# Two Transformer passes in one kernel: each engine's order of work written out over two tiles

### Which function is being tuned?

```python
def _L0_ffn_ref(x, Wqkv, q_scale, k_scale, Wo, ln_g, ln_b, W1, b1, W2, b2):
    for i in range(6):
        x = attn_layer(shift_tokens(x), Wqkv[i], q_scale[i], k_scale[i], Wo[i]) + x
        x = ffn_layer(shift_tokens(x), ln_g[i], ln_b[i], W1[i], b1[i], W2[i], b2[i]) + x
    return x

def attn_layer(x, Wqkv, qs, ksc, Wo):
    q, k, v = split_heads(x @ Wqkv)
    q, k = l2norm(q) * qs, l2norm(k) * ksc
    q = q * cos * scale + rotate_half(q) * sin * scale
    k = k * cos / scale + rotate_half(k) * sin / scale
    sim = q @ k.T * 8.0                # own window of 32 and the one before it, masked
    return (softmax(sim) @ v) @ Wo

def ffn_layer(x, g, bln, W1, b1, W2, b2):
    xn = (x - mean(x)) / sqrt(var(x) + 1e-05) * g + bln
    a, gate = split(xn @ W1 + b1, 2)
    return a * gelu(gate) @ W2 + b2

# reference(): _L0_attn_ref is a recurrence over time, 1024 steps
x = x + 0.5 * _L0_ffn_ref(layernorm(x), ...)
x = x + _L0_attn_ref(layernorm(x), ...)
x = x + 0.5 * _L0_ffn_ref(layernorm(x), ...)
x = x + _L1_attn_ref(layernorm(x), ...)
x = x + 0.5 * _L1_ffn_ref(layernorm(x), ...)
x = x + _L1_attn_ref(layernorm(x), ...)
x = x + 0.5 * _L1_ffn_ref(layernorm(x), ...)
```

### What was edited?

It replaces the loops of PE, DVE, ACT and POOL over single tiles by loops over two tiles with the order of every operation written out. The transposes of q and k, their copies by ACT, and the two centrings are calls of their own for each half. The wait for the making of the next layer's weights moves from the values to the turned probabilities. The variances of the feed-forward rows are written by DVE beside the sums of squares, and the epsilon is added from a table of floors in the first step of the inverse root, so the ACT operation for it is gone. Most functions return at once for tiles out of range. The core of the diff, with the loops that are replaced left out since the kernel above shows them:

```diff
...
+def rsqrt_of(dve, done, at, total, floor, v, y, t):
...
+    step(dve.scalar_tensor_tensor(out=v, in0=total, scalar=1e-24, in1=floor, op0=ALU.max, op1=ALU.add))
...
+    def turn_q(n, half):
+        if not 0 <= n < N:
+            return
+        if half == 0:
+            pe.wait_ge(s.q_scaled, n + 1)
+            if n:
+                pe.wait_ge(s.centred, 2 * n)
+        for k in range(half * HALF, (half + 1) * HALF):
+            last = pe.transpose(sc[:, k * P:(k + 1) * P], c.t1[n % 2][:, k * P:(k + 1) * P], c.ident[:, :])
+        last.then_inc(s.q_turned, 1)
+
+    def turn_k(n, half):
+        if not 0 <= n < N:
+            return
+        if half == 0:
+            pe.wait_ge(s.k_scaled, n + 1)
+        pe.wait_ge(s.qt_ready, 2 * n + half + 1)
+        for k in range(half * HALF, (half + 1) * HALF):
+            last = pe.transpose(sc[:, k * P:(k + 1) * P], c.t1[n % 2][:, INNER + k * P:INNER + (k + 1) * P], c.ident[:, :])
+        last.then_inc(s.k_turned, 1)
 
...
-            before, j = divmod(n + 1, TILES)
-            if before + 1 < N // TILES and 6 <= j < 8:
-                pe.wait_ge(s.wv_ready, 2 * (before + 1) + j - 5)
-            if before + 1 < N // TILES and 8 <= j < 12:
-                pe.wait_ge(s.wvo_ready, 4 * (before + 1) + j - 7)
...
+        layer, j = divmod(n + 2, TILES)
         if pc == 0:
             pe.wait_ge(s.v_ready, 4 * n + 1)
+            if layer + 1 < N // TILES and 6 <= j < 8:
+                pe.wait_ge(s.wv_ready, 2 * (layer + 1) + j - 5)
+            if layer + 1 < N // TILES and 8 <= j < 12:
+                pe.wait_ge(s.wvo_ready, 4 * (layer + 1) + j - 7)
...
+    def make_weights(i):
+
+        layer, j = divmod(i, TILES)
+        if layer + 1 < N // TILES and 6 <= j < 12:
+            pe.wait_ge(s.v_ready, 4 * (i - 2) + 1)
+            if j < 8:
+                turn_weights(layer + 1, j - 6)
+            else:
+                join_weights(layer + 1, j - 8)
+
     for half in range(2):
         turn_weights(0, half)
     for hq in range(4):
         join_weights(0, hq)
...
+    for i in range(0, N + 8, 2):
+        f = i // 2
+
+        project_q(i)
+        values(i - 3, 3)
+        lins(f - 3)
+        values(i - 2, 0)
+        attend(i - 3)
+        make_weights(i)
+        project_k(i)
+        turn_output(i - 3)
+        turn_probs(i - 2, 0)
+        turn_q(i - 1, 0)
+        turn_q(i - 1, 1)
+        turn_probs(i - 2, 1)
+        rows(f - 2)
+        turn_k(i - 1, 0)
+        turn_k(i - 1, 1)
+        values(i - 2, 1)
+        contract(f - 3)
+        values(i - 2, 2)
+        score(i - 1)
+        values(i - 2, 3)
+
+        project_q(i + 1)
+        values(i - 1, 0)
+        turn_q(i, 0)
+        attend(i - 2)
+        turn_k(i, 0)
+        make_weights(i + 1)
+        turn_q(i, 1)
+        back(f - 2)
+        turn_probs(i - 1, 0)
+        project_k(i + 1)
+        turn_k(i, 1)
+        turn_probs(i - 1, 1)
+        gates(f - 2)
+        values(i - 1, 1)
+        score(i)
+        turn_output(i - 2)
+        values(i - 1, 2)
...
+        dve.wait_ge(t2_free, n + i)
...
     def squares_q(n):
+        if not 0 <= n < N:
+            return
+        dve.wait_ge(s.q_sq, n + 1)
         if n:
-            dve.wait_ge(s.newton, NEWTON * n)
+            dve.wait_ge(s.newton, norm_runs(n - 1, N) + 1)
         dve.tensor_reduce(c.ssq[:, 0:HEADS], heads(sq[:, 0:INNER]), AX.X, ALU.add).then_inc(s.q_ssq, 1)
 
     def squares_k(n):
+        if not 0 <= n < N:
+            return
+        dve.wait_ge(s.k_sq, n + 1)
+        if n:
+            dve.wait_ge(s.newton, norm_runs(n - 1, N) + 1)
         dve.tensor_reduce(c.ssq[:, HEADS:2 * HEADS], heads(sq[:, INNER:]), AX.X, ALU.add).then_inc(s.k_ssq, 1)
...
-            dve.wait_ge(s.f_var, g + 1)
+        if g >= 0:
+            dve.wait_ge(s.f_aggr, GROUP * (min(g, G - 1) + 1))
...
-            dve.bn_aggr(c.fmv[:, j, :], c.fstat[:, j, :]).then_inc(s.f_aggr, 1)
+            dve.bn_aggr(c.ssq[:, 2 * HEADS + 2 * j:2 * HEADS + 2 * j + 2], c.fstat[:, j, :]).then_inc(s.f_aggr, 1)
...
-            dve.tensor_scalar(c.fxn[:, j, :], fb[:, j * P:(j + 1) * P], c.fmv[:, j, 0:1], c.rnorm[:, 2 * HEADS + j:2 * HEADS + j + 1],
+            k = 2 * HEADS + 2 * j
+            dve.tensor_scalar(c.fxn[:, j, :], fb[:, j * P:(j + 1) * P], c.ssq[:, k:k + 1], c.rnorm[:, k + 1:k + 2],
                               ALU.subtract, ALU.mult).then_inc(s.f_xn, 1)
...
+        largest(i - 2)
+        centre(i - 2, 0)
+        residual(i - 4)
+        centre(i - 2, 1)
+        rotate_q(i)
+        row_sums(i - 2)
+        invert(i - 2)
+        squares_q(i)
+        multiply(f - 3)
+        residual(i - 3)
+        squares_k(i)
+        statistics(f - 2)
+        norms(i, f - 2)
+        finish(f - 3)
+        rotate_k(i)
+        normalise(f - 2, i)
+        largest(i - 1)
+
+        centre(i - 1, 0)
+        centre(i - 1, 1)
+        row_sums(i - 1)
+        invert(i - 1)
+        rotate_q(i + 1)
+        squares_q(i + 1)
+        squares_k(i + 1)
+        rotate_k(i + 1)
+        if i + 1 < N:
+            norms(i + 1, f - 2)
...
-            act.wait_ge(s.pv_done, n)
+            act.wait_ge(s.pv_done, n if w == NW - 1 else max(n - 1, 0))
...
-    def variance(g, n):
-
-        act.wait_ge(s.f_aggr, GROUP * (g + 1))
-        act.wait_ge(s.newton, norm_runs(n, N))
-        act.activation(c.ssq[:, 2 * HEADS:], c.fmv[:, :, 1], ACT.Identity, bias=c.eps[:, :]).then_inc(s.f_var, 1)
...
+        take_values(i - 3, 2)
+        square_q(i)
+        take_values(i - 3, 3)
+        exponent(i - 2)
+        take_values(i - 2, 0)
+        keep_made(i)
+        take_output(i - 3)
+        square_k(i)
+        take_probs(i - 2, 0)
+        take_q(i - 1, 0)
+        take_q(i - 1, 1)
+        take_probs(i - 2, 1)
+        take_k(i - 1, 0)
+        take_values(i - 2, 1)
+        take_k(i - 1, 1)
+        take_values(i - 2, 2)
+
+        take_values(i - 2, 3)
+        exponent(i - 1)
+        square_q(i + 1)
+        take_q(i, 0)
+        take_values(i - 1, 0)
+        keep_made(i + 1)
+        take_k(i, 0)
+        scale(f - 2)
+        take_q(i, 1)
+        take_probs(i - 1, 0)
+        square_k(i + 1)
+        take_probs(i - 1, 1)
+        take_k(i, 1)
+        take_output(i - 2)
+        take_values(i - 1, 1)
+        gelu(f - 2)
+
...
+        norm_q(i - 1)
+        if layer + 1 < N // TILES and 6 <= j < 14:
+            tables(layer + 1, (j - 6) // 2)
+        norm_k(i - 1)
+        shift(i + 1)
+        norm_probs(i - 2)
+        shift_rows(f - 2)
+        move_k(i - 1)
+        add_q(i)
+        norm_q(i)
+        add_k(i)
+
+        move_k(i)
+        norm_k(i)
+        norm_probs(i - 1)
+        shift(i + 2)
+        add_q(i + 1)
+        add_k(i + 1)
...
-        c.ssq, c.rnorm, c.ntmp = (sb(x + nm, [P, 2 * HEADS + GROUP]) for x in ("ssq", "rnorm", "ntmp"))
-        c.eps = sb("eps" + nm, [P, 1])
+        c.ssq, c.floor, c.nv, c.rnorm, c.ntmp = (sb(x + nm, [P, 2 * HEADS + 2 * GROUP]) for x in ("ssq", "floor", "nv", "rnorm", "ntmp"))
...
```

More of the change, by code:

```diff
@@ L85, in rsqrt_steps, with step @@
     step(dve.tensor_scalar(v, v, add, least, ALU.add, ALU.max))
+    step(dve.tensor_scalar(y.bitcast(I32), v.bitcast(I32), 1, None, ALU.logical_shift_right))
+    step(dve.tensor_scalar(y.bitcast(I32), y.bitcast(I32), -1.0, RSQRT_SEED, ALU.mult, ALU.add))
+    for _ in range(3):
+        step(dve.tensor_tensor(t, y, y, ALU.mult))
+        step(dve.scalar_tensor_tensor(out=t, in0=t, scalar=-0.5, in1=v, op0=ALU.mult, op1=ALU.mult))
+        step(dve.scalar_tensor_tensor(out=y, in0=t, scalar=1.5, in1=y, op0=ALU.add, op1=ALU.mult))
+    assert k == NEWTON
+def rsqrt_of(dve, done, at, total, floor, v, y, t):
+    k = 0
+    def step(instruction):
+        nonlocal k
+        k += 1
+        instruction.then_inc(done, 1)
+        dve.wait_ge(done, at + k)
+    step(dve.scalar_tensor_tensor(out=v, in0=total, scalar=1e-24, in1=floor, op0=ALU.max, op1=ALU.add))
     step(dve.tensor_scalar(y.bitcast(I32), v.bitcast(I32), 1, None, ALU.logical_shift_right))
@@ L495, in rows @@
     def rows(g):
+        if not 0 <= g < G:
+            return
         pe.wait_ge(s.fx_ready, 2 * g + 2)
@@ L538, in tensor_program @@
         join_weights(0, hq)
[L539 to L584, removed]
@@ L611, in rotate_q @@
     def rotate_q(n):
+        if not 0 <= n < N:
+            return
         dve.wait_ge(s.table, 4 * (tile_place(n)[0] + 1))
         dve.wait_ge(s.q_sq, n + 1)
-        if n:
-            dve.wait_ge(s.k_sum, n)
         if n >= 2:
             dve.wait_ge(s.q_turned, 2 * (n - 1))
-        rotate(0, n, s.q_prod)
+        rotate(0, n, s.q_prod, s.k_sum)
     def rotate_k(n):
+        if not 0 <= n < N:
+            return
         dve.wait_ge(s.k_sq, n + 1)
-        dve.wait_ge(s.q_sum, n + 1)
         if n >= 2:
             dve.wait_ge(s.k_turned, 2 * (n - 1))
-        rotate(1, n, s.k_prod)
+        rotate(1, n, s.k_prod, s.q_sum)
     def squares_q(n):
+        if not 0 <= n < N:
```

(153 more changed lines are left out.)

26 lines of the change are left out of this document (19 added, 7 removed).

### What did one profiled run look like?

One profiled execution on the slowest core, in us unless ns is written; L12 is line 12 of the kernel. 1 busy time (PEld: TensorE's weight loads), 2 busy tenths in 40 slices (PEclk: granted clock), 3 DMA queues, 4 the chain that ended last, 5 costly groups with the idle time before them and its releaser, 6 DMA issues. The chain is left out here.

```text
span 8052.9 us, 181012 instructions
## 1 busy us (share of the span) xinstructions
PE 5837.5 (72%) x65140; PEld 4016.0 (50%) x65140; DVE 5538.3 (69%) x26419; ACT 3194.4 (40%) x8144; POOL 2454.3 (30%) x2301
## 2 busy tenths in 40 slices
PE   6778787777766666666666666667777877787687
PEld 3444444444446565655656565634444444444444
DVE  5666666666657777777777777756666666666566
ACT  3555555555532222222222222235555555555411
POOL 4555555555520000000000000045555555555200
PEclk8999999999975555555555555579999999999888
DMA  1000000000000000000000000000000000000000
GB/s 41 1 14 12 4 12 4 12 4 1 1 4 2 2 2 2 2 2 2 2 2 2 2 2 2 2 27 1 14 12 4 12 4 12 4 1 1 8 2 12
DMA packets 31480, 50.62 MB, mean 6 GB/s; under 512 B 2192, under 2 KB 24427, under 8 KB 28907
## 3 DMA queue, kind: packets, MB, share of 16 engines
q1 hardware_dynamic: 30158, 38.45, 1.5%
q10 hardware_dynamic: 412, 0.42, 0.0%
HBM read 37.81 MB, written 1.05 MB: 5 GB/s over the span
## 5 line engine op out<-in xcount | busy, mean ns | idle before, releaser
L1184 PE MATMUL g_bank<-hbuf,Wgates 128*128 128x2 f32 x2048 | 601.2, 363 | 1025.4 <-DVE hbuf L1272 970.7
L1184 PEld LDWEIGHTS g_bank<-hbuf,Wgates 128*128 128x128 f32 x2048 | 513.3, 311 | 1141.2 <-DVE hbuf L1272 1085.7
L1292 POOL TENSOR_TENSOR xB<-hbuf,xA 128x32 f32 x64 | 16.4, 256 | 2854.2 <-DVE hbuf L1272 2854.2
L1226 ACT ACTIVATE tg<-g_bank 128x2 f32<-128x2 f32 x1024 | 176.8, 173 | 1693.6 <-PE g_bank L1184 1693.6
L1196 PE MATMUL e_bank<-tg,Weg 128*128 128x2 f32 x2048 | 579.3, 352 | 0.0
L1168 PEld LDWEIGHTS s_bank<-hparts,Wparts 128*128 128x128 bf16 x12288 | 571.3, 117 | 0.0
L1246 DVE TENSOR_SCALAR sg<-es 128x4 f32<-128x4 f32 x1024 | 174.1, 170 | 557.2 <-ACT es L1228 557.2
L1196 PEld LDWEIGHTS e_bank<-tg,Weg 128*128 128x128 f32 x2048 | 515.1, 312 | 0.0
L1168 PE MATMUL s_bank<-hparts,Wparts 128*128 128x2 bf16 x12288 | 469.4, 165 | 0.0
L1263 DVE SCALAR_TENSOR_TENSOR no<-ex,iso,fno 128x1 f32<-128x1 f32 x2048 | 351.2, 212 | 3.6 <-issue 1.6
L1282 DVE SCALAR_TENSOR_TENSOR cn<-ex,sg,fcn 128x1 f32<-128x1 f32 x2048 | 351.7, 213 | 0.0
(11 more groups left out here) (591 smaller groups left out, 17278.9 us busy)
## 6 DMA issues: line engine op xcount, KB each, us to landing
Wqk0a<-in_L_ffn_Wqkv SPq DMA_DIRECT2D x3, 1024.0 KB
Wva<-in_L_ffn_Wqkv SPq DMA_DIRECT2D x6, 512.0 KB, 6.0
Woa<-in_L_ffn_Wo SPq DMA_DIRECT2D x6, 512.0 KB, 7.1
Wqk1a<-in_L_ffn_Wqkv SPq DMA_DIRECT2D x3, 1024.0 KB
Wqk0b<-in_L_ffn_Wqkv SPq DMA_DIRECT2D x3, 1024.0 KB
Wvb<-in_L_ffn_Wqkv SPq DMA_DIRECT2D x6, 512.0 KB, 6.2
Wob<-in_L_ffn_Wo SPq DMA_DIRECT2D x6, 512.0 KB, 7.4
Wqk1b<-in_L_ffn_Wqkv SPq DMA_DIRECT2D x3, 1024.0 KB
```

Source lines behind the costliest of these rows:

```text
L1184: pe.matmul(g_bank[j][:, s * B:(s + 1) * B], Wg[:, 3, 1, :], h, start=False, stop=True, skip_group_check=True).then_inc(g_done, 1)
L1226: act.activation(tg[:, :], g_bank[j][:, s * B:(s + 1) * B], ACT.Tanh).then_inc(tg_ready, 1)
```

### How fast was the old version?

| | |
|---|---|
| time, median of 3 runs | 8059.28 us (8055.85 to 8065.77) |
| the profiled execution | 8055.14 us, span 8052.9 us |
| busy over the span | PE 72%, DVE 69%, PE weight load 50%, ACT 40%, POOL 30% |
| granted PE clock, mean over the span | 0.781 |

### Faster or slower?

The kernel now needs 10.5% less time.

The kernel after takes 7213.09 us (median of four runs, 7212.95 to 7218.72) against 8057.57 us before (median of four runs, one more than above): a ratio of 0.8952, 95% interval 0.8937 to 0.8968.

What follows compares the result with a forecast made beforehand. TensorE was taken to bound the Transformer passes, at about 23.5 us per tile, 4.9 us of it idle. Closing 60% of 4.5 us of waits, 2.7 us x 192 tiles, saves about 520 us: 7540 us, range 7380 to 7740.

Steps and rivals of the forecast that it cites:

- TensorE holds the pace: In the Transformer passes TensorE computes 158.35 of 200 us, more than any other engine, at a granted clock of 0.99.
- upper bound: All named TensorE waits in the passes close: 4.5 us per tile x 192 tiles of both passes = 864 us.
- the variances that no longer go over ScalarE: Feed-forward variances: 71.3 us of VectorE's waits per 1800 us, off TensorE's path, counted as no gain.
- taking 60% of it: Only 60% of the 864 us was expected to be gained: 2.7 us x 192 tiles, about 520 us.
- can't close: VectorE's waits for row sums behind the exponential and squares of k behind a projection stay, beside 16.3 us work per tile.
- takes no work from TensorE: TensorE's work per tile stays about 18.6 us; the change only moves what stands between, about 4.9 us idle.
- the bank that values and probabilities share: Ahead of the value products TensorE waited 100.1 + 91.1 us in 1800 for ScalarE to empty it; should mostly close.
- the transpose back: TensorE waited 82.7 us in 1800 for the feed-forward rows' transpose; half a tile later, this should mostly close.
- The way to the other side: TensorE's fixed order stands behind operands GpSimd scales late, adding 1 us per tile: about 8250 us; chance of slower 0.06.

### Why the direction was right and the size wrong

**Main cause.** Every engine works through a fixed list, and the change orders the lists so that what TensorE needs next is ready when it gets there. In the first pass (300 to 1800 us) TensorE's share of busy time went from 79% to 95%, and its idle time from 4.9 to 1.0 us per tile. No work was removed from it: it does the same 65140 matmuls. Of the 841.5 us by which the profiled span fell, 718 are idle time of TensorE that closed, and 123.5 are matmuls that no longer run at the lower clock.

**Right: TensorE holds the pace, and its waits are most of the gain.** The forecast's upper bound (4.5 us of named waits per tile, 864 us) is nearly what came, in part by luck: the idle time that closed is 718/192 = 3.7 us per tile, and the rest is the clock, which the bound doesn't hold. The forecast counted nothing for the variances that no longer go over ScalarE. With them put back, all else as after, the kernel took 7216.8 us against 7213.1, no measurable difference; in the single-tile loop this was not tried.

**Wrong: taking 60% of it.** This is the step that failed. The discount, to 2.7 us per tile, rested on VectorE: 16.3 us of work per tile, and waits that "can't close", the row sums of the softmax behind the exponential and the squares of k behind the projection; it charged them to TensorE. The first did close in one of two tiles: VectorE rotates the next tile's q while ScalarE takes the exponential. With only that undone, row sums first again, the kernel took 7451.8 us, some 240 us more (130 us of TensorE's idle time, 105.5 of slower matmuls); in one place compared the projection of k waited 3.04 instead of 0.46 us. An order of one engine can hide a wait that its data dependences seem to force, when an independent operation is ready just then. The second did not close: VectorE still waits 84.9 us in 1500 for the squares of k, and 45.0 us for the exponential of the other tile, and TensorE is busy for 95% all the same. So VectorE's waits need not become TensorE's. The idle time that closed was 3.7 us per tile, not 2.7, which is some 200 us.

**Wrong: "takes no work from TensorE", read as the same busy time.** The matmuls are the same, but the forecast's row came from a stretch at a clock of 0.99, and the pass before had a mean of 0.97, with some 3.5 us at the lower clock behind some of the stretches in which TensorE mostly stood. That is 123.5/192 = 0.64 us per tile that no sum of waits shows and that the forecast put at nothing. With the 200 us above it makes up what the forecast of some 520 us lacked.

**Half right: which waits mattered.** The forecast put most of the gain on the bank that values and probabilities share (191 of 346 us of waits in 1800). In the loop of before, other work put between the uses of that bank brought 175 us alone (7883.9 us), though it closed 2.5 us per tile of waits there, about 480 us by their labels, and part of those at the transpose back of the feed-forward rows. About 2.0 us per tile came up again, half of it at the projection of k and the attention product, and the matmuls got 58 us slower. And in the kernel after, taking three feed-forward products out of the gaps between uses of that bank cost 81 us, though TensorE's new waits were 2.35 us per pair of tiles, 226 us.

For the transpose back the forecast's 2.1 us per pair (some 200 us) came near by luck: moved half a pair later, on top of the spread bank, it brought 174 us (7714.5 us), but its wait was down to 0.74 us per pair, 71 us, by then; 84 us are faster matmuls.

What else was tried was the round of the bank of q and k (project, square, rotate, twice per tile) through TensorE, ScalarE and VectorE. One by one, in the single-tile loop with both of these moves (7714.5 us), the projection of q ahead of the attention product, the rotation of q ahead of the row sums and the rotation of k behind the inverse root gave 7657.0, 7584.5 and 7492.0 us; of the last two steps, 45 and 73 us are faster matmuls and only 22 and 29 us closed idle time. The rotation first without the early projection cost some 190 us (7902.0 us; 117 us of it slower matmuls), in a run in which the exponential was moved on ScalarE too. So the parts are not a sum of gains. That each pays once the operation that it waits for comes early enough is how the traces read; no run shows it by itself.

**Open.** 280 us lie between the best single-tile loop tried and the kernel after. Its trace names squares of q behind the gelu (125.7 us of VectorE's waits in 1500) and the variances behind the copies of k (124.8 us) as the next waits; whether mending these two in a single-tile loop would reach the time of after, or it needs the two different tiles, was not tried. At least two more parts of the change stand in no single-tile run: GpSimd's new order, and the later wait of the rotation for GpSimd's sum (in the kernel after it stands between the two products of the rotation, `dve.wait_ge(t2_free, n + i)`, before it stood ahead of both).

**The way to the other side.** The forecast's fear was that GpSimd scales k late and TensorE's queue stops behind it. It did not happen: TensorE's longest kind of wait for GpSimd after is 16.1 us in 1500, for the scaled probabilities.

### What carries over to other kernels?

A wait's label says what came last, not what is gained by closing it: with in-order engines look at what would be waited for next, and follow the round that several engines share. Ahead of an operation that must wait, put an independent one of the same engine that is ready; moved without that, much the same lines cost some 190 us in one order, and gained some 70 in another. Read the clock over the whole stage, not over one good stretch: TensorE that stands for a few microseconds can pay again in slower matmuls, here 123.5 us over the kernel.

### What did the hardware show?

The clock's fall could be brought back with one moved line, the row sums put ahead of the rotation of q again in the kernel after: a wait of 3.04 us ahead of the projection of k, then 3.53 us for four matmuls that took 1.98, granted clock 0.50, the lower of the two levels (1.2 of 2.4 GHz). Over the kernel the same 65140 matmuls took 5819.5 instead of 5714.0 us. Standing does not always do it: in the kernel before the clock stayed at 1.00 behind a stretch with 0.41 us of TensorE's work in 2.

VectorE's busy time contains time in which it stands behind GpSimd. In the kernel after (rows picked from the order of time; L107 and L108 are the first two lines of the inverse root):

```profile
1012.06 2.36 POOL L1052 TENSOR_TENSOR t10a<-t10a,t2a 128x1024 f32<-128x1024 f32 x1
...
1012.50 1.97 DVE L107 SCALAR_TENSOR_TENSOR nva<-ssqa,floora 128x36 f32<-128x36 f32 x1 [0.19 <-DVE ssqa L772]
...
1034.39 2.37 POOL L1059 TENSOR_TENSOR t11a<-t11a,t2a 128x1024 f32<-128x1024 f32 x1 [3.76 <-DVE t2a L665]
1034.44 2.35 DVE L108 TENSOR_SCALAR rnorma<-nva 128x36 int32<-128x36 int32 x1
```

Operations on 36 columns that take 0.18 to 0.20 us alone took 1.97 and 2.35 us and ended with GpSimd's sum. From 300 to 1800 us 39 of 79 executions of L107 and 40 of 79 of L108 took over 0.4 us, and each of these ended within 0.12 us of the end of a GpSimd operation. The Trainium skill says in "SBUF — State Buffer", section "Who interferes with whom", that a VectorE instruction with two inputs in SBUF contends with a GpSimd one that reads SBUF, and that one in a two-port mode contends with GpSimd, whoever issues second being blocked for the whole instruction of the other. The trace agrees for L107, which has two inputs in SBUF (1.97 us); L108 has one, and no row here shows its mode.

The change rewrote the first step of the inverse root from one input to two, and VectorE stands there longer than before: its first line took 0.77 us on average (58.4 us in 76), and L107 and L108 take 1.06 and 1.28 us. Whether the rewriting or the new orders do that, no run shows. These two lines take 184.5 us of the 1500 (83.5 and 101.0), some 30 of it work, so VectorE's 87% busy is at most about 77% of work.
